# Layer 1 attention: the first batch's 24 row loads issued from GpSimd, the stores alone on SyncE

## The chip, the cores and the metric

The kernel runs on one core of one Trainium2 chip. The metric is the device time of one execution in microseconds (us). Three runs of the kernel before took 2128.52, 2128.54 and 2129.89 us; the median is 2128.54 us.

The engines are named as in the profile: PE (TensorE, matmuls), PEld (its weight loads), DVE (VectorE), ACT (ScalarE), POOL (GpSimd), SP (SyncE). SP computes nothing here, it issues DMA transfers and waits on semaphores. An engine executes its own instructions in order; a wait that isn't met holds up everything behind it on that engine. Transfers issued by SP go to one DMA queue (q1, "hardware_dynamic"), those issued by POOL to another (q0, "software_dynamic"). Both are served by the core's 16 DMA engines.

## The reference, cut to what matters

Two layers, each an attention block and an expert block with adaptive layer normalisation, on x of 2 batches x 1024 tokens x 256 columns. The change lies in layer 1's attention, a quadratic one without softmax, for 16 heads of 16 columns:

```
h = _layernorm(x, axis=-1) * (1 + ca) + sa
q = (hidden_states @ Wq.T).reshape(b, t, H, D)
k = (hidden_states @ Wk.T).reshape(b, t, H, D)
v = (hidden_states @ Wv.T).reshape(b, t, H, D)
q = _feature_map(q, gamma, beta)
k = _feature_map(k, gamma, beta)
q = q * D ** (-0.5)
attn = jnp.einsum('bqhd,bkhd->bhqk', q, k) ** 2
mask = jnp.tril(jnp.ones((t, t), dtype=bool))
attn = jnp.where(mask, attn, 0.0)
o = jnp.einsum('bhqk,bkhd->bqhd', attn, v)
z = jnp.sum(attn, axis=-1)
o = o / (jnp.swapaxes(z, 1, 2)[..., None] + EPS)
o = o.reshape(b, t, H * D)
return o @ Wo.T
```

`_feature_map` is a layer normalisation over the 16 columns of a head. Everything is float32; the kernel splits operands into a high part and a low remainder and multiplies these.

## The kernel before, in words

The program is written out by hand as one instruction list for each engine, with semaphores between them. Its order of stages: layer 0 attention for batch 0 and 1, layer 0 experts (39 slots of 128 tokens), layer 1 attention, layer 1 experts (4 rounds of 16 dense experts, the last 800 us).

In layer 1's attention `project_columns(1, b)` runs for batch 0 and then for batch 1, and only then `attend(1, 0)` works through both batches in eight groups of four heads. `project_columns` has, for each batch, eight units, in the order q and k of column half c=0, then q and k of c=1, each for token half h=0 and h=1; below, unit n means n = 0 to 7 in this order. For each unit PE makes a product of 128 columns x 512 tokens (L1935), ACT writes its high part to the staging tile `STGR` (L1197) and its square to `ON` (L1201), and DVE writes the low part to `STGR` (L1498). PE sums the squares (L2052, one unit's sum two units later). After unit 7 come three sums, the products for V (L1935 again, form WH,HTR) with PE's transposes of the sums between them (L2077), and DVE's scaling of V (L1512).

`STGR` has room for one q pair and one k pair of units. It doesn't hold the rows as `attend` needs them: there each head's 16 rows of high and low part must stand stacked in three row groups of 16 partitions of `Q`, `KA` or `KB`. The rearrangement goes through DRAM. `staged_out` stores a whole pair (128 partitions x 2 x 1024 elements, 1024 KB) to `qk_mem`, and `stacked_rows` reads it back with six loads of 256 KB, each into 16 partitions. There are eight stores (2 batches x 2 column halves x q, k) and 48 loads. In this text S1 to S8 are the stores in their order: S1 and S2 are q and k of batch 0, c=0; S3 and S4 of batch 0, c=1; S5 and S6 of batch 1, c=0; S7 and S8 of batch 1, c=1.

What sets the order around the change:

- ACT may write a unit to `STGR` only when the store that read that space has landed (`stg_out`). Units 4 and 5 of batch 1 wait for S5, units 6 and 7 for S6, units 0 and 1 of batch 1 for S3, units 2 and 3 for S4.
- All of these transfers are issued by SP, in one order: S1, S2, 12 loads of c=0, S3, S4, 12 loads of c=1, then S5 to S8. The 24 loads of batch 1 follow much later, when `attend` has freed the rows.
- The loads into `Q`, `KA`, `KB` wait for POOL's two memsets that zero `Q` (`q_zero`), and the first six of them for S1, the next six for S2.
- PE's first product of groups 0, 2, 4 and 6 of `attend` (L2131) waits for 12 loads each (`qk_rows`).
- ACT's first write to `PR` in `attend` waits for S7 and S8 (`staging_free`), since `STGR` lies in the same memory as `PR`.

POOL's list at this place is: 32 indirect loads into `Q` (L1067), the two memsets (L1072), then `mask(1, 0)`, which works on the tiles of `attend`.

Of the kernel before, what the change touches and what calls it, by code (L numbers as in the profile page):

```python
# [5 lines left out]
F32 = mybir.dt.float32  # L6
# [11 lines left out]
B = 2  # L18
# [4 lines left out]
HD = D // HN  # L23
NQ = 4
# [17 lines left out]
STK = 64  # L42
# [24 lines left out]
def adaln_kernel(nc, x, cT0, wmod0, wqkv0, bqkv0, wo0, bo0, wg, w1, w3, w2,  # L67
                 cT1, wmod1, wqkv1, wo1, gamma, beta, gw1, ew1, consts, out):
    ctx = ExitStack()
    with ctx:  # L70
# [3 lines left out]
        def tally(name):  # L74
            return Tally(sem(name))
# [7 lines left out]
        qk_mem = nc.dram_tensor("qk_mem", [B, 2, 2, P, 2, S], F32, kind="Internal").ap()  # L83
# [227 lines left out]
        stg_out = {what: tally(f"stg_out_{what}") for what in "qk"}  # L311
        sums_out = tally("sums_out")
        sums_tr = tally("sums_tr")
        qk_rows = [tally(f"qk_rows{n}") for n in range(2)]
        x_hat = tally("x_hat")
        scaled = tally("scaled")
        h_ready = tally("h_ready")
# [117 lines left out]
        for L, b in UNITS:  # L435
            if (L, b) == (0, 0):
                for what in ("ones", "KA", "KB"):
                    stage_init.plan((L, what))
                stage_init.plan((L, b), 6)
            elif L == 0:  # L440
                stage_init.plan((L, b), 6)
            for t in range(TB if L else 0):
                for what in (xn_ready, xn_tr, v_mm, v_ready):
                    what.plan((L, b, t))
            for what in (ht_raw, htt_hi, htt_lo) if L else ():
                for h in range(2):
                    for k in range(KC):
                        what.plan((L, b, h, k))
            for u in UNIT_PARTS if L else ():
                for what in (qk_mm, stg_hi, stg_lo, sq_ready, sum_mm):  # L450
                    what.plan((L, b) + u)
            if L:
                for what in (rk_ready, sums_out, sums_tr):
                    what.plan((L, b))
                for c in range(2):
                    qk_rows[c].plan((L, b), 16 * 12)
                    for what in "qk":
                        stg_out[what].plan((L, b, c), 16)
                continue
            for t in range(TB):  # L460
                qkv_done.plan((L, b, t))
                q_ready.plan((L, b, t))
                v_ready.plan((L, b, t))
                stage_hi.plan((L, b, t), 2)
                stage_lo.plan((L, b, t), 2)
                for what in ("q", "k"):
                    for h in range(2):
                        stk_tr.plan((L, b, t, what, h))
                for h in range(2):
                    stk_q.plan((L, b, t, h))  # L470
                    stk_ka.plan((L, b, t, h))
                    stk_kb.plan((L, b, t, h))
# [283 lines left out]
        class Links:  # L756
# [5 lines left out]
            def __call__(self, ins):  # L762
                self.n += 1
                ins.then_inc(self.sem, 1)
                self.eng.wait_ge(self.sem, self.n)

        def staging_free(eng, L, b):
            if L == 0:
                stk_ka.wait(eng, (L, b, TB - 1, 1))
                stk_kb.wait(eng, (L, b, TB - 1, 1))  # L770
                return
            for what in "qk":
                stg_out[what].wait(eng, (L, B - 1, 1))
            v_mm.wait(eng, (L, B - 1, TB - 1))
# [10 lines left out]
        def _(sp):  # L785
# [80 lines left out]
            def staged_out(L, b, c, what):  # L866
                stg_lo.wait(sp, (L, b, c, what, 1))
                sp.dma_start(qk_mem[b, c, "qk".index(what)],
                             STGR[:, "qk".index(what), :, :].bitcast(F32)).then_inc(stg_out[what].sem, 16)

            def stacked_rows(L, b, c, what):

                stg_out[what].wait(sp, (L, b, c))
                src = qk_mem[b, c, "qk".index(what)].rearrange("(p h d) n s -> h n d p s", p=4, h=2)
                for h in range(2):
                    dst = (Q if what == "q" else K[h])[STK * h:STK * h + 3 * HD, 4 * c:4 * c + 4, :].bitcast(F32)
                    for r, n in ((0, 0), (1, 0), (2, 1)) if what == "q" else ((0, 0), (1, 1), (2, 0)):
                        sp.dma_start(dst[HD * r:HD * r + HD], src[h, n]).then_inc(qk_rows[c].sem, 16)

            for c in range(2):  # L880
                staged_out(1, 0, c, "q")
                staged_out(1, 0, c, "k")
                sp.wait_ge(q_zero, c + 1)
                stacked_rows(1, 0, c, "q")
                stacked_rows(1, 0, c, "k")
            for c in range(2):
                staged_out(1, 1, c, "q")
                staged_out(1, 1, c, "k")
            for c in range(2):
                st_done.wait(sp, (1, 0, "st", 2 * c + 1, TB - 1, 3))  # L890
                stacked_rows(1, 1, c, "q")
                stacked_rows(1, 1, c, "k")


            st_done.wait(sp, LAST_ST)
# [24 lines left out]
        def _(pool):  # L920
# [149 lines left out]
            pool.wait_ge(g_used, T)  # L1070
            for c in range(2):
                pool.memset(Q[:, 4 * c:4 * c + 4, :].bitcast(F32), 0.0).then_inc(q_zero, 1)  # L1072
            mask(1, 0)

            x_new.wait(pool, ("A", 1, 1, TB - 1))
# [850 lines left out]
        def _(pe):  # L1926
# [172 lines left out]
            def attend(L, b):  # L2099
                for st in STEPS[L]:  # L2100
                    key = (L, b) + st
                    if L == 1 and st[0] == "st" and st[2:] == (0, 0) and st[1] % 2 == 0:
                        qk_rows[st[1] % NQ // 2].wait(pe, (L, st[1] // NQ))
                    if st[0] == "ont":
                        t = st[1]
                        on_ready.wait(pe, (L, b, "otr", NQ - 1, t // 4))
                        output_transposes_of(L, 0, t)
                    if st[0] == "prj":
                        t = st[1]
                        ont.wait(pe, (L, 0, t))  # L2110
                        free((L, 0, "prj", t))
                        output_product(L, 0, t, PS[:, bank[(L, 0, "prj", t)], 0:D])
                    if st[0] == "max":
                        max_products(L, b, st)
                    elif st[0] == "ms":
                        ms_ready.wait(pe, key)
                        free(key)
                        pe.transpose(PS[0:64, bank[key], 0:P], MS[:, :, :, :].rearrange("p j h i -> p (j h i)"),
                                     ident).then_inc(ms_tr.sem, 1)
                    elif st[0] == "st":  # L2120
                        _, g, k, j = st
                        if k == 0 and j == 0 and L == 0:
                            m_rows.wait(pe, (L, b, "ms", g))
                        free(key)
                        pair, keys = 2 * (g % NQ) + j // 2, K[j % 2]
                        for c in range(2):
                            lo, hi = max(k * P, 512 * c), 512 * (c + 1)
                            if lo >= hi:
                                continue
                            to = bank[key] + (c if k < 4 else 0)  # L2130
                            ins = pe.matmul(PS[:, to, lo - 512 * c:512], keys[:, pair, k * P:(k + 1) * P], Q[:, pair, lo:hi],  # L2131
                                            start=True, stop=True)
                        ins.then_inc(st_done.sem, 1)
                    elif st[0] == "pv":
                        _, g, k, c = st
                        p_mask.wait(pe, (L, b, "st", g, k, 3))
                        if g >= NQ:
                            v_moved.wait(pe, (L, 1, k))
                        if k == 0 and g:
                            o_evac.wait(pe, (L, b, "pv", g - 1, 4 * c + 3, c))  # L2140
                        lo, hi = max(k * P, 512 * c), 512 * (c + 1)
                        for j in range(4):
                            ins = pe.matmul(PS[32 * j:32 * j + HD + 1, 4 + c, lo - 512 * c:512], V[:, k, 4 * (g % NQ) + j, :],  # L2143
                                            PR[:, k % 2, j, lo:hi], start=k == 0, stop=k == 4 * c + 3,
                                            skip_group_check=True)
                        ins.then_inc(pv_done.sem, 1)
                    elif st[0] == "otr":
                        _, g, half = st
                        free(key)
                        o_evac.wait(pe, (L, b, "pv", g, 4 * half + 3, half))  # L2150
                        for a in range(4):
                            t = 4 * half + a
                            ins = pe.transpose(PS[:, bank[key], a * P:(a + 1) * P], OT[:, t * P:(t + 1) * P], ident)  # L2153
                        ins.then_inc(o_tr.sem, 1)
# [250 lines left out]
```

## Time and profile before

| | |
|---|---|
| median of 3 runs | 2128.54 us |
| profiled execution | 2129.07 us, of which the span is 2127.2 us |
| PE busy | 1837.0 us, 86% of the span |
| DVE, ACT, POOL busy | 60%, 30%, 26% |
| layer 1 `project_columns`, both batches | about 998 to 1100 us of the span |
| transfers in the stretch 1000 to 1105 us | 14.72 MB |

The profile is one execution, with its times counted from the start of the span. The rows further below come from it: the chain of work that ended last, the waits, the instructions of one engine in order of time (start, duration, engine, line, operation, output<-input, how many, and in brackets the idle time before and what ended it), the DMA view of a stretch, and a table of stretches. In the DMA view a stretch is cut in 40 equal slices: a digit is the busy share of the 16 DMA engines in tenths, and below it stands what they moved in GB/s.

### The profile page before, as it was taken

The page shows a single profiled execution, that of the slowest core. Times are in us where ns is not written, and L with a number is a line of the kernel's source. Part 1 is how long each engine was busy: PE and PEld are TensorE (multiplying, and loading weights), DVE is VectorE, ACT ScalarE, POOL GpSimd, SP SyncE. Part 2 cuts the span into 40 slices and gives each one's busy share as a digit, 9 for nine tenths or more (in the row PEclk, how much of TensorE's full clock was granted, in tenths as well). Part 3 has the DMA queues.
Part 4 walks back from the last instruction along what each step waited for, and adds up shares of the span by engine and source line. Part 5 has one row for each costly group of instructions (what it writes and reads, how often), then busy time and mean ns, then how long its engine had stood idle before and what let it go on. Part 6 is the DMA issues. An engine that isn't in the chain of part 4 may idle for free.

```text
span 2127.2 us, 30519 instructions
## 1 busy us (share of the span) xinstructions
PE 1837.0 (86%) x9786; PEld 1356.4 (64%) x9786; DVE 1278.3 (60%) x3055; ACT 633.1 (30%) x1126; POOL 559.0 (26%) x847
## 2 busy tenths in 40 slices
PE   4799878997189999972759997899999999999998
PEld 3655465545179889961434444588778877887886
DVE  7777257754623333348335556866676676667668
ACT  2446543564222222235326664300100020001000
POOL 5312351224636454024004443300001001100000
PEclk8889997997589999995979998899999999999999
DMA  9100000002323332021944501000000000000001
GB/s 364 56 3 2 2 1 2 2 4 67 124 84 118 100 101 67 31 90 42 172 105 54 66 1 45 20 30 20 20 20 30 20 11 30 20 30 12 29 10 40
DMA packets 62357, 108.85 MB, mean 51 GB/s; under 512 B 7444, under 2 KB 41750, under 8 KB 61208
## 3 DMA queue, kind: packets, MB, share of 16 engines
q1 hardware_dynamic: 55992, 82.32, 14.6%
q0 software_dynamic: 6240, 24.91, 3.7%
q8 instruction: 73, 1.20, 0.2%
q14 instruction: 52, 0.43, 0.1%
HBM read 69.33 MB, written 37.88 MB: 50 GB/s over the span
## 4 chain that ended last, share of the span: by engine, by line
PE 74%; DVE 14%; DMA 4%; issue 3%; ACT 3%; POOL 2%; SPq 0%; POOLq 0%; DVEq 0%; ACTq 0%
PE PS L1935 49%; PE PS L2131 7%; PE PS L2143 6%; PE PS L1977 4%; DMA qk_mem<-STGR 3%; POOL slot_mem L1036 2%; DVE MP L1522 1%; PE PS L2234 1%; DVE AC L1868 1%; ACT PR L1227 1%; PE PS L2028 1%; PE PS L1946 1%; PE PS L1981 1%; ACT KA L1158 1%; PE PS L2153 1%
## 5 line engine op out<-in xcount | busy, mean ns | idle before, releaser
L1868 DVE SCALAR_TENSOR_TENSOR AC<-PS,WP,AC 128x256 f32<-128x256 f32 x896 | 392.5, 479 | 204.8 <-PE PS L1935 199.6
L1935 PE MATMUL PS<-EH,XH 128*128 128x512 f32 x1024 | 410.0, 400 | 0.3
L1935 PE MATMUL PS<-EH,XL 128*128 128x512 f32 x1024 | 404.7, 395 | 0.0
L1935 PE MATMUL PS<-EL,XH 128*128 128x512 f32 x1024 | 404.4, 395 | 0.0
L1227 ACT ACTIVATE PR<-PS 128x1024 f32<-128x1024 f32 (+4 forms) x448 | 271.7, 653 | 204.3 <-PE PS L2131 202.5
L999 POOL TENSOR_SCALAR_AFFINE_SELECT PR<-PR 128x128 f32<-128x128 f32 x512 | 147.9, 294 | 448.9 <-ACT PR L1227 391.5
L1084 POOL TENSOR_TENSOR EL<-ER,EH 128x1024 fp32r<-128x1024 f32 x32 | 77.4, 2419 | 638.9 <-ACT EH L1318 638.9
L1522 DVE TENSOR_REDUCE MP<-PS 128x1 f32<-128x512 f32 (+3 forms) x384 | 196.4, 552 | 63.2 <-PE PS L1977 45.4
L1935 PEld LDWEIGHTS PS<-EH,XH 128*128 128x128 f32 x1024 | 193.0, 189 | 45.5 <-DVE AC L1868 2.0
L1935 PEld LDWEIGHTS PS<-EH,XL 128*128 128x128 f32 x1024 | 193.0, 188 | 45.4
L1935 PEld LDWEIGHTS PS<-EL,XH 128*128 128x128 f32 x1024 | 193.2, 189 | 42.3
L1318 ACT ACTIVATE EH<-ER 128x1024 fp32r<-128x1024 f32 x32 | 34.0, 1061 | 535.4 <-PE PS L1935 535.4
L1935 PE MATMUL PS<-WB,XTH 128*128 x624 | 182.6, 374 | 2.2 <-DVE XTL L1763 1.1
L2143 PE MATMUL PS<-PR,V 128*17 128x512 f32 (+3 forms) x1536 | 156.7, 495 | 3.2 <-POOL PR L999 3.2
L2131 PE MATMUL PS<-Q,KA 128*128 128x512 f32 (+3 forms) x384 | 131.1, 397 | 6.2 <-DVE PR L1598 4.9
L2131 PE MATMUL PS<-Q,KB 128*128 128x512 f32 (+3 forms) x384 | 126.9, 386 | 7.8 <-ACT PR L1227 5.9
L2131 PEld LDWEIGHTS PS<-Q,KA 128*128 128x128 f32 x384 | 65.0, 191 | 104.0 <-ACT PR L1227 57.0
L1935 PEld LDWEIGHTS PS<-WB,XTH 128*128 128x128 f32 x624 | 113.7, 189 | 18.0 <-issue 2.8
L1935 PE MATMUL PS<-WB,XTL 128*128 x312 | 114.7, 368 | 0.0
L1772 DVE TENSOR_TENSOR GG<-PS,SI 128x512 f32<-128x512 f32 x78 | 48.7, 625 | 100.7 <-PE PS L1935 100.7
L1935 PE MATMUL PS<-WB,HH 128*128 x546 | 103.1, 289 | 5.3 <-issue 3.6
L2131 PEld LDWEIGHTS PS<-Q,KB 128*128 128x128 f32 x384 | 65.9, 192 | 40.2 <-ACT PR L1227 24.6
(317 smaller groups left out, 2813.5 us busy)
## 6 DMA issues: line engine op xcount, KB each, us to landing
slot_mem<-OT SPq DMA_DIRECT2D x68, 256.0 KB, 3.2
ER<-in_ew SPq DMA_DIRECT2D x64, 256.0 KB, 2.8
R<-in_w POOLq DMA_DIRECT2D x12, 896.0 KB, 5.1
qk_mem<-STGR SPq DMA_DIRECT2D x8, 1024.0 KB, 15.3
Q<-qk_mem SPq DMA_DIRECT2D x24, 256.0 KB, 10.1
RW<-in_w POOLq DMA_DIRECT2D x6, 896.0 KB, 5.8
XT<-slot_mem SPq DMA_DIRECT2D x39, 128.0 KB, 2.0
slot_mem<-YO SPq DMA_DIRECT2D x39, 128.0 KB, 1.7
```

Of the source, the lines that this page charges most:

```text
L999: pool.affine_select(out=diag, in_=diag, compare_op=ALU.is_ge, fill=0.0, base=0, pattern=[[1, P]], channel_multiplier=-1).then_inc(p_mask. ...
L1036: pool.indirect_dma_start(slot_mem[:, :], bass.IndirectOffsetOnAxis(ap=IX[:, c, t:t + 1], axis=0), HF[:, t, :], None).then_inc(scattered, 16)
L1084: pool.tensor_tensor(EL[:, par, :, :, :], ER[:, par, :, :, :], EH[:, par, :, :, :].bitcast(F32), ALU.subtract).then_inc(er_lo, 1)
L1227: act.activation(PR[:, k % 2, j, k * P:S], src, ACT.Exp if L == 0 else ACT.Square, scale=1.0 if L else 0.25).then_inc(p_act.sem, 1)
L1318: act.activation(EH[:, par, :, :, :], ER[:, par, :, :, :], ACT.Copy).then_inc(er_hi, 1)
L1522: dve.tensor_reduce(MP[:, j, i, c:c + 1], PS[:, bank[key], 0:w], AX_X, ALU.max).then_inc(max_red.sem, 1)
L1772: dve.tensor_tensor(GG[:, c0:c0 + w], PS[:, 2 * h + 1, 0:w], SI[:, c0:c0 + w], ALU.mult).then_inc(up_gate, 1)
L1868: dve.scalar_tensor_tensor(out=acc, in0=PS[:, 2 + t % 4, e * D:(e + 1) * D], scalar=weights[:, t, e:e + 1], in1=acc, op0=ALU.mult, op1=ALU ...
L1935: ins = pe.matmul(out_, a, w, start=first and n == 0, stop=last and n == len(pairs) - 1, skip_group_check=True)
L1977: ins = pe.matmul(PS[:, to, 0:w], Q[:, pair, i * P:(i + 1) * P], keys[:, pair, c0:c0 + w], start=True, stop=not last, skip_group_check=True)
L2131: ins = pe.matmul(PS[:, to, lo - 512 * c:512], keys[:, pair, k * P:(k + 1) * P], Q[:, pair, lo:hi], start=True, stop=True)
L2143: ins = pe.matmul(PS[32 * j:32 * j + HD + 1, 4 + c, lo - 512 * c:512], V[:, k, 4 * (g % NQ) + j, :], PR[:, k % 2, j, lo:hi], start=k == 0, ...
```

## The change

The 24 loads of batch 0 move from SP's list to POOL's. The function `stacked_rows` gets the issuing engine as an argument and stands in front of the engines' blocks. SP then issues all eight stores in a row, each when its unit pair is ready, and after them batch 1's loads as before. POOL issues batch 0's loads behind its memsets and ahead of `mask(1, 0)`, and waits itself for S1 to S4. As batch 0's and batch 1's loads now come from different engines, each batch has semaphores of its own for them.

```diff
@@ -311,7 +311,7 @@
-        qk_rows = [tally(f"qk_rows{n}") for n in range(2)]
+        qk_rows = [[tally(f"qk_rows{b}_{n}") for n in range(2)] for b in range(B)]
@@ -453,7 +453,7 @@
-                    qk_rows[c].plan((L, b), 16 * 12)
+                    qk_rows[b][c].plan((L, b), 16 * 12)
@@ -764,6 +764,15 @@
+        def stacked_rows(eng, L, b, c, what):
+
+            stg_out[what].wait(eng, (L, b, c))
+            src = qk_mem[b, c, "qk".index(what)].rearrange("(p h d) n s -> h n d p s", p=4, h=2)
+            for h in range(2):
+                dst = (Q if what == "q" else K[h])[STK * h:STK * h + 3 * HD, 4 * c:4 * c + 4, :].bitcast(F32)
+                for r, n in ((0, 0), (1, 0), (2, 1)) if what == "q" else ((0, 0), (1, 1), (2, 0)):
+                    eng.dma_start(dst[HD * r:HD * r + HD], src[h, n]).then_inc(qk_rows[b][c].sem, 16)
@@ -868,28 +877,14 @@
-            for c in range(2):
-                staged_out(1, 0, c, "q")
-                staged_out(1, 0, c, "k")
-                sp.wait_ge(q_zero, c + 1)
-                stacked_rows(1, 0, c, "q")
-                stacked_rows(1, 0, c, "k")
-            for c in range(2):
-                staged_out(1, 1, c, "q")
-                staged_out(1, 1, c, "k")
+            for b in range(B):
+                for c in range(2):
+                    staged_out(1, b, c, "q")
+                    staged_out(1, b, c, "k")
             for c in range(2):
                 st_done.wait(sp, (1, 0, "st", 2 * c + 1, TB - 1, 3))
-                stacked_rows(1, 1, c, "q")
-                stacked_rows(1, 1, c, "k")
+                stacked_rows(sp, 1, 1, c, "q")
+                stacked_rows(sp, 1, 1, c, "k")
@@ -1070,6 +1065,10 @@
                 pool.memset(Q[:, 4 * c:4 * c + 4, :].bitcast(F32), 0.0).then_inc(q_zero, 1)
+            pool.wait_ge(q_zero, 2)
+            for c in range(2):
+                stacked_rows(pool, 1, 0, c, "q")
+                stacked_rows(pool, 1, 0, c, "k")
             mask(1, 0)
@@ -2100,7 +2099,7 @@
-                        qk_rows[st[1] % NQ // 2].wait(pe, (L, st[1] // NQ))
+                        qk_rows[st[1] // NQ][st[1] % NQ // 2].wait(pe, (L, st[1] // NQ))
```

SP's list before, from the last small load ahead of layer 1 to the first of batch 1's loads (L868 are the stores, L878 the loads):

```order
L802 DMA GB<-in_beta 128x16
L868 DMA qk_mem<-STGR 128x2048 x2
L878 DMA Q<-qk_mem 16x4x1024 x6
L878 DMA KA<-qk_mem 16x4x1024 x3
L878 DMA KB<-qk_mem 16x4x1024 x3
L868 DMA qk_mem<-STGR 128x2048 x2
L878 DMA Q<-qk_mem 16x4x1024 x6
L878 DMA KA<-qk_mem 16x4x1024 x3
L878 DMA KB<-qk_mem 16x4x1024 x3
L868 DMA qk_mem<-STGR 128x2048 x4
L878 DMA Q<-qk_mem 16x4x1024 x6
```

SP's list at the same place in the changed kernel (L877 are the stores, L774 batch 1's loads):

```order
L811 DMA GB<-in_beta 128x16
L877 DMA qk_mem<-STGR 128x2048 x8
L774 DMA Q<-qk_mem 16x4x1024 x6
L774 DMA KA<-qk_mem 16x4x1024 x3
L774 DMA KB<-qk_mem 16x4x1024 x3
```

The two groups of 12 loads are gone from between the stores; nothing else of SP's list has moved.

POOL's list in the changed kernel, from the memsets to the first tiles of `attend`, with the semaphores that a row waits for:

```order
L1067 MEMSET Q 128x4096 [waits g_used]
L1067 MEMSET Q 128x4096
L774 DMA Q<-qk_mem 16x4x1024 [waits stg_out_q,q_zero]
L774 DMA Q<-qk_mem 16x4x1024 x5
L774 DMA KA<-qk_mem 16x4x1024 [waits stg_out_k]
L774 DMA KA<-qk_mem 16x4x1024 x2
L774 DMA KB<-qk_mem 16x4x1024 x3
L774 DMA Q<-qk_mem 16x4x1024 [waits stg_out_q]
L774 DMA Q<-qk_mem 16x4x1024 x5
L774 DMA KA<-qk_mem 16x4x1024 [waits stg_out_k]
L774 DMA KA<-qk_mem 16x4x1024 x2
L774 DMA KB<-qk_mem 16x4x1024 x3
```

In the kernel before, these memsets are followed at once by the first AFFINE_SELECT of `mask(1, 0)`; now 24 DMA issues with four waits stand between the two.

## Rows read from the trace of the kernel before

**Rows 1.** The page's chain that ended last, its shares of the span by line
```profile
PE PS L1935 49%; PE PS L2131 7%; PE PS L2143 6%; PE PS L1977 4%; DMA qk_mem<-STGR 3%; POOL slot_mem L1036 2%; DVE MP L1522 1%; PE PS L2234 1%; DVE AC L1868 1%; ACT PR L1227 1%; PE PS L2028 1%; PE PS L1946 1%; PE PS L1981 1%; ACT KA L1158 1%; PE PS L2153 1%
```
**Rows 2.** The waits of 1040 to 1100 us: who waited for whom, total, times, longest
```profile
ACT STGR L1197 <- DMA qk_mem<-STGR: 30.7, 3, 26.2
```
**Rows 3.** The chain that ended last, 960 to 1110 us: start, duration, what
```profile
1022.22 25.69 DMA qk_mem<-STGR
...
1054.10 25.31 DMA qk_mem<-STGR
```
**Rows 4.** SP's DMA issues in order of time, 960 to 1150 us
```profile
1010.23 4.25 SPq L868 DMA_DIRECT2D qk_mem<-STGR  x2
1014.58 3.91 SPq L878 DMA_DIRECT2D Q<-qk_mem  x6
...
1022.22 2.56 SPq L868 DMA_DIRECT2D qk_mem<-STGR  x2
...
1054.10 33.92 SPq L868 DMA_DIRECT2D qk_mem<-STGR  x4
...
1146.18 2.67 SPq L878 DMA_DIRECT2D Q<-qk_mem  x6
```
**Rows 5.** The DMA view of 1000 to 1105 us, 40 slices of 2.6 us
```profile
DMA  0000849999999999999899999999996273600000
GB/s 0 0 0 0 350 200 265 167 114 115 120 119 115 126 120 120 147 415 356 106 139 119 119 117 125 123 117 120 161 428 281 97 303 144 256 6 0 0 0 0
...
Q<-qk_mem SPq DMA_DIRECT2D x12, 256.0 KB, 10.9
```
**Rows 6.** ACT in order of time, 985 to 1110 us
```profile
1008.15 0.69 ACT L1197 ACTIVATE STGR<-PS,BC 128x512 fp32r<-128x512 f32 x1 [0.96 <-PE PS L1935]
...
1014.65 0.69 ACT L1197 ACTIVATE STGR<-PS,BC 128x512 fp32r<-128x512 f32 x1 [1.31 <-PE PS L1935]
...
1022.96 0.68 ACT L1201 ACTIVATE ON<-PS,BC 128x512 f32<-128x512 f32 x1
...
1048.00 0.69 ACT L1197 ACTIVATE STGR<-PS,BC 128x512 fp32r<-128x512 f32 x1 [4.22 <-DMA qk_mem<-STGR]
...
1079.50 0.69 ACT L1197 ACTIVATE STGR<-PS,BC 128x512 fp32r<-128x512 f32 x1 [26.23 <-DMA qk_mem<-STGR]
...
1081.22 0.70 ACT L1201 ACTIVATE ON<-PS,BC 128x512 f32<-128x512 f32 x1
...
1100.95 4.54 ACT L1227 ACTIVATE PR<-PS 128x1024 f32<-128x1024 f32 x5 [14.06 <-PE PS L2131]
```
**Rows 7.** PE in order of time, 1000 to 1102 us
```profile
1002.99 0.77 PE L1935 MATMUL PS<-HTR,WH 128*128 128x512 f32 x1 [1.49 <-DVE HTR L1492]
...
1024.95 0.39 PE L1935 MATMUL PS<-WH,HTR 128*128 128x256 f32 x1
...
1041.77 0.48 PE L1935 MATMUL PS<-HTR,WH 128*128 128x512 f32 x1 [1.46 <-DVE HTR L1492]
...
1088.32 0.38 PE L1935 MATMUL PS<-WH,HTR 128*128 128x256 f32 x1
...
1100.18 0.73 PE L2131 MATMUL PS<-Q,KA 128*128 128x512 f32 x2 [0.52 <-DVE VR L1512]
```
**Rows 8.** Stretches: us, busy of PE, PEld, DVE, ACT, POOL, clock, DMA share, GB/s
```profile
1062.00:1070.00 8.00, 0.00 (x0) 0.00 (x0) 0.00 (x0) 0.00 (x0) 0.00 (x0) 0.50 1.03 119
```
**Rows 9.** POOL in order of time, 900 to 1125 us
```profile
978.45 1.03 POOL L1067 DMA_INDIRECT Q<-slot_mem,IX  x1 [0.30 <-issue]
986.26 6.99 POOL L1072 MEMSET Q<- 128x4096 f32 x2 [6.79 <-DVE GT L1808]
1102.05 0.29 POOL L999 TENSOR_SCALAR_AFFINE_SELECT PR<-PR 128x128 f32<-128x128 f32 x1 [108.80 <-ACT PR L1227]
```
**Rows 10.** POOL's direct loads of R: duration of an issue in ns, and issue to landing
```profile
L1028 POOL DMA_DIRECT2D R<-in_w x12: 727/752/802, 592.4 to 799.9; - x12
...
DMA to landing us min/median/max: 4.9/5.1/5.4
```

More of the change, by code:

```diff
@@ L869, in staged_out @@
                              STGR[:, "qk".index(what), :, :].bitcast(F32)).then_inc(stg_out[what].sem, 16)
[L871 to L878, printed above, removed]
-            for c in range(2):
-                staged_out(1, 0, c, "q")
-                staged_out(1, 0, c, "k")
-                sp.wait_ge(q_zero, c + 1)
-                stacked_rows(1, 0, c, "q")
-                stacked_rows(1, 0, c, "k")
-            for c in range(2):
-                staged_out(1, 1, c, "q")
-                staged_out(1, 1, c, "k")
+            for b in range(B):
+                for c in range(2):
+                    staged_out(1, b, c, "q")
+                    staged_out(1, b, c, "k")
             for c in range(2):
                 st_done.wait(sp, (1, 0, "st", 2 * c + 1, TB - 1, 3))
-                stacked_rows(1, 1, c, "q")
-                stacked_rows(1, 1, c, "k")
+                stacked_rows(sp, 1, 1, c, "q")
+                stacked_rows(sp, 1, 1, c, "k")
             st_done.wait(sp, LAST_ST)
```

## The prediction

> **What bounds the kernel now.** I read the page first, and in it the chain that ended last. TensorE's lines lead it, but one entry is no engine: the stores of the staging tile take 3% of the span [rows 1], which is about 64 us of 2127. Then the chain in order of time around them: it has two long pieces, 25.69 us from 1022.22 and 25.31 us from 1054.10, each a wait for a store [rows 3]. The first begins with S3's issue, the second with S5's [rows 4]. The view of waits says who stood still: ScalarE's writes to the staging tile, 30.7 us in three waits [rows 2], of which ScalarE's own rows show two: 4.22 us before unit 0 of batch 1 at 1048.00 (for S3) and 26.23 us before unit 4 at 1079.50 (for S5) [rows 6]. All else stands still with it: in 1062 to 1070 us no engine has an instruction, and the granted clock there is 0.50, 1.2 GHz [rows 8], while the DMA engines are fully busy [rows 8].
>
> The question is then why a 1 MB store needs 25 us. S1, with an idle queue, was issued at 1010.23 and had landed when the first load was issued at 1014.58 [rows 4]: 4.35 us. The DMA view shows two speeds at full occupation: plateaus of 114 to 126 GB/s and single slices of 415 and 428 GB/s [rows 5]. The plateaus follow the 12 loads, the peaks the stores. S3 is issued at 1022.22 right behind 12 loads on one queue, and S5 at 1054.10 behind the next 12 [rows 4]. Twelve loads are 12 x 262,144 bytes = 3.15 MB, at 118 GB/s 26.6 us. That is the wait: the stores stand in line behind loads that nobody needs yet, since attend's first product comes at 1100.18 [rows 7].
>
> **The two prices.** A store of 1.05 MB at 415 GB/s occupies the engines for 2.5 us; the rest of the 4.35 us, 1.8 us, is issue and receipt. A row of a store is 8 KB and a row of a load 4 KB, so at these speeds one row occupies one of 16 engines for 16 x 8192 / 415e3 = 0.32 us and 16 x 4096 / 118e3 = 0.56 us. A store has 128 rows, 8 for each engine; a load has 4 for each.
>
> **The change part by part.** SP loses 24 issues and the waits between them, and keeps eight stores, each issued when its units are ready. POOL gains 24 issues. Their cover: POOL ends its memsets at 993.25 and has nothing until 1102.05 [rows 9]. An issue of a direct load on POOL takes 752 ns, for a load of four times the rows [rows 10]; 24 of them are at most 18 us. The first six wait for S1, the next for S2 and so on, as on SP; the last can't be issued before S4 lands. Behind POOL's issues stands mask, needed around 1077, so the issues cost nothing. The semaphores per batch cost nothing, the number of waits is unchanged. Batch 1's loads start from attend's own progress (1146.18 for the first [rows 4]) and move with it.
>
> On ScalarE, S3 is now issued at its own time. S1 followed ScalarE's write of unit 1 (1008.15) by 2.1 us [rows 4, 6]; batch 0's units come about 2.6 us apart, so S3 (unit 5) goes out near 1019.4 instead of 1022.22 and S4 near 1024.5. Even at 8.8 us (below) they land by 1036, before batch 1's first product starts at 1041.77 [rows 7]. The 4.2 us wait is gone.
>
> For batch 1 I take batch 0's rhythm, which met no wait: from the first product at 1002.99 [rows 7] it is 5.2 us to unit 1's write, 11.7 us to unit 4's (1014.65), 20.7 us to the end of unit 7's square (1022.96 + 0.68) [rows 6], and 22.0 us to the first product for V (1024.95) [rows 7]. Put on 1041.77: unit 1's write 1046.9, S5's issue 1049.0, unit 4's write 1053.4, V's first product 1063.7. In the profile now V's first product of batch 1 is at 1088.32 [rows 7]. So:
>
> - Upper end, the stores are not held up by the loads: S5 lands at 1049.0 + 4.35 = 1053.35, just in time. The gain is 1088.32 - 1063.7 = 24.6 us.
> - Lower end, the two queues take turns row by row and their times add: 8 x (0.56 + 0.32) = 7.0, with 1.8 a store takes 8.8 us. S5 lands at 1057.8. S6 is issued 3.9 us after S5 (S2 against S1: 1010.23 + 4.25 is the second's end [rows 4]) but its rows start when S5's end, 1056.0; it lands at 1064.8. Units 6 and 7 then take four back-to-back ScalarE instructions, 2.4 us (1079.50 to 1081.92 [rows 6]), and V's first product follows 1.3 us later: 1068.5. The gain is 19.8 us.
>
> The sum of both is in the same currency, the shift of V's first product. Behind it the stretch to attend is the same work as now. I take 23 us, nearer the upper end: a 4 KB load row takes longer than an 8 KB store row, so what slows it isn't the DMA engine but something the loads share among themselves, and a load row should shorten while neighbours carry store rows. The trace has no stretch with both kinds on two queues, so both ends stay in the range.
>
> What is late next? Three things. ScalarE's first write to PR waits for S7 and S8; at the lower end S8 is issued at 1068, its rows start at 1070.0 and it lands at 1078.8, against 1100.95 - 19.8 = 1081.2 for that write [rows 6]: 2.4 us of cover. At the upper end the cover is larger. The 12 loads of c=0 must land by 1077; at 27 us from 1015 plus two stores they have by 1048. The 12 of c=1 are needed where group 2 starts, 1146 now [rows 4] and 1123 then. All 24 take 53 us of the engines, with six stores 68 us: done by 1084.
>
> The sum: span 2127.2 - 23 = 2104.2 us; the profiled execution took 1.9 us more than its span and 0.5 us more than the median, so 2105.6 us.
>
> **The rivals.**
>
> 1. The loads keep the engines all the same: per turn the loads' queue gives more than one row. With two rows per turn a store takes 8 x 1.44 + 1.8 = 13.3 us; S5's rows end at 1060.5 and S6 lands at 1073.8, V starts at 1077.5, the gain is 10.8 us: 2117.8. For it speaks that nothing in the trace excludes it. Chance 0.08.
>
> 2. The change doesn't do what it says: the DMA engines serve in order of arrival, or hand the loads out a whole transfer or more at a time. All 24 loads are then ahead of S5. From 1014.6 they need 53 us, with 2.5 for S2 and 5 for S3 and S4, to 1075.1; S5 lands at 1079.4 as now, S6 at 1082, V starts at 1085.6: 2.7 us gained, 2125.9. For it: both queues use the same 16 engines, which are full [rows 5]. Against it: the wait is one of order, not of volume, unless the order is kept. Chance 0.10.
>
> 3. Slower: POOL's queue carries one load after the other, each to its landing. The 24 loads must land by 1146 or group 2's product waits: from 5.5 us per load on, (1146 - 1014.6) / 24, the kernel gets slower. At 6.5 us they end at 1170.6, 24 us late: 2153. For it: a load on SP's queue took 10.9 us to land [rows 5], though with others ahead of it. Against: an 896 KB load of POOL lands in 5.1 us [rows 10], and one of 256 KB should take less. Chance 0.04.
>
> The forecast keeps 0.78.
>
> On rival 2 the Trainium skill has a rule (DMA: Bandwidth & Descriptors, Issuing engines are not separate DMA queues): transfers of any issuing engine end up on the same 16 engines, and issuing from several saves only sequencer time. Taken by the letter it gives rival 2's time. The same page (Queues, rings and completion order) says that each DMA engine goes round robin over the queues that have work, packet by packet, which gives the forecast's turns; it also calls 9 to 17 descriptors a typical packet, and by that an engine would hand out two or more whole loads per turn, again near rival 2. No row here shows two loaded queues at once, so none of this is settled by the trace.
>
> **How the numbers follow.** The likeliest case has its own range: 24.6 us gained with some earlier products is 2103, 19.8 us gained is 2109. Eight in ten want more than its 0.78, so the range reaches to rival 1: 2102 to 2118. A measurement of this kernel can tell about 0.2%, 4.3 us, from no change. Faster by more: the forecast, rival 1 and a little of rival 2 between them, 0.88. Within: the rest of rival 2, 0.08. Slower: rival 3, 0.04.
>
> **What the changed profile would show.** The chain's share of the stores falls from 3% to about 1% or less, and ScalarE's wait for them from 30.7 us to under 10. The DMA view loses its 118 GB/s plateaus in favour of mixed slices above 150 GB/s. Group 0's first product stands near 1077 instead of 1100.18, and the stretch from it to the end is as long as now. POOL's 24 issues stand between 1014 and 1050. I'm wrong if S5 still needs 20 us or more (rivals 1 and 2), if that first product is ended by a load, or if group 2's first product waits for one (rival 3).

## The result, and the profile of the changed kernel

The changed kernel takes 2111.54 us (median of 4 runs, 2110.15 to 2113.29). The kernel before, run beside it, has a median of 2129.22 us over 4 runs. The ratio is 0.9917, 95% interval 0.9900 to 0.9934: 0.8% faster, with no change outside the interval, by 17.7 us where 23 was forecast. The time lies in the prediction's whole range of 2102 to 2118 us, but above the 2103 to 2109 of its likeliest case. The profiled execution has a span of 2110.4 us against 2127.2, 16.8 us less.

The page's chain, its shares by line: the stores fall from 3% [rows 1] to 1%.

```profile
PE PS L1934 50%; PE PS L2130 7%; PE PS L2142 6%; PE PS L1976 4%; POOL slot_mem L1031 1%; DVE MP L1521 1%; PE PS L2233 1%; DVE AC L1867 1%; ACT PR L1226 1%; PE PS L2027 1%; PE PS L1945 1%; PE PS L1980 1%; DMA qk_mem<-STGR 1%; ACT KA L1157 1%; PE PS L1960 1%
```

The waits of 1040 to 1100 us: ScalarE's waits for stores are halved, 15.0 us where there were 30.7 [rows 2].

```profile
ACT STGR L1196 <- DMA qk_mem<-STGR: 15.0, 2, 12.8
```

The chain that ended last (start, duration, what) keeps one long piece instead of two [rows 3]. It begins with S5's issue, now at 1046.20:

```profile
1046.20 15.87 DMA qk_mem<-STGR
```

ScalarE in order of time. Units 0 to 3 of batch 1 no longer wait for a store (unit 0 did, 4.22 us [rows 6]); unit 4 waits 12.84 us for S5 instead of 26.23, and unit 6 2.16 us for S6.

```profile
1044.12 0.69 ACT L1196 ACTIVATE STGR<-PS,BC 128x512 fp32r<-128x512 f32 x1 [1.38 <-PE PS L1934]
...
1048.05 0.69 ACT L1196 ACTIVATE STGR<-PS,BC 128x512 fp32r<-128x512 f32 x1 [1.30 <-PE PS L1934]
...
1062.15 0.69 ACT L1196 ACTIVATE STGR<-PS,BC 128x512 fp32r<-128x512 f32 x1 [12.84 <-DMA qk_mem<-STGR]
...
1066.73 0.69 ACT L1196 ACTIVATE STGR<-PS,BC 128x512 fp32r<-128x512 f32 x1 [2.16 <-DMA qk_mem<-STGR]
```

PE in order of time: the first product of batch 1, its first product for V, and the first of attend. They stood at 1041.77, 1088.32 and 1100.18 [rows 7].

```profile
1039.59 0.47 PE L1934 MATMUL PS<-HTR,WH 128*128 128x512 f32 x1 [1.46 <-DVE HTR L1491]
...
1071.15 0.39 PE L1934 MATMUL PS<-WH,HTR 128*128 128x256 f32 x1
...
1082.93 0.74 PE L2130 MATMUL PS<-Q,KA 128*128 128x512 f32 x2 [0.52 <-DVE VR L1511]
```

V's first product has moved by 17.2 us and attend's by 17.25. The stage itself, from batch 0's first product to attend's first, took 97.2 us (1002.99 [rows 7] to 1100.18) and now takes 80.4 (1002.56 to 1082.93). That is 16.8 us less, as much as the span lost, so the whole gain lies in this stage. What precedes it is 0.4 us shorter in this execution and what follows it 0.45 us longer.

POOL in order of time: the 24 issues in four groups, then mask, which waits for ScalarE and not for them. They were covered by POOL's idle time of [rows 9], and none took longer than 0.6 us.

```profile
1013.62 3.12 POOL L774 DMA_DIRECT2D Q<-qk_mem  x6 [20.81 <-DMA qk_mem<-STGR]
1017.49 1.50 POOL L774 DMA_DIRECT2D KA<-qk_mem  x3 [0.74 <-DMA qk_mem<-STGR]
1018.98 1.50 POOL L774 DMA_DIRECT2D KB<-qk_mem  x3
1035.74 2.99 POOL L774 DMA_DIRECT2D Q<-qk_mem  x6 [15.26 <-DMA qk_mem<-STGR]
1040.37 1.50 POOL L774 DMA_DIRECT2D KA<-qk_mem  x3 [1.64 <-DMA qk_mem<-STGR]
1041.86 1.50 POOL L774 DMA_DIRECT2D KB<-qk_mem  x3
1084.80 0.29 POOL L994 TENSOR_SCALAR_AFFINE_SELECT PR<-PR 128x128 f32<-128x128 f32 x1 [41.45 <-ACT PR L1226]
```

The DMA view of 1000 to 1105 us, to be read beside [rows 5]:

```profile
DMA  0002779999999999999999999989100000000000
GB/s 0 0 0 100 300 300 201 137 130 126 137 317 343 384 195 128 123 130 120 133 123 189 378 364 329 151 325 396 50 0 0 0 0 0 6 0 0 0 0 0
DMA packets 3076, 14.74 MB, mean 140 GB/s; under 512 B 512, under 2 KB 512, under 8 KB 2048
```

The plateaus of slow slices haven't gone. There are still two, four slices of 126 to 137 GB/s from about 1018 on and six of 120 to 133 from about 1039 on, and S5 was issued inside the second, at 1046.20. A window cut to just that piece, from S5's issue to 1056, shows how the two queues share. It counts packets by queue. Those under 512 bytes mark the ends of transfers: the view above has 512 of them for its 32 transfers, one for each of the 16 engines. The others are rows.

```profile
DMA packets 375, 1.22 MB, mean 124 GB/s; under 512 B 78, under 2 KB 78, under 8 KB 375
...
q0 software_dynamic: 375, 1.22, 104.6%
```

For 9.8 us after its issue not one row of S5 moves: all 375 packets belong to the loads. 297 of them are rows, 18.6 for each of the 16 engines. S5's first row starts at 1056.26 and its last ends at 1060.92. From 1056 to 1062 the picture is another:

```profile
q1 hardware_dynamic: 182, 1.36, 71.7%
q0 software_dynamic: 184, 0.61, 28.2%
```

Now packets go one for one, and the load rows are much shorter: 0.61 MB are 149 rows of 4 KB in 28.2% of 16 x 6 us, 0.18 us each. The 1.36 MB of the stores are 166 rows of 8 KB in 71.7%, 0.41 us each. In the window 1048 to 1055 only load rows moved, 214 of them, and took 0.55 us each:

```profile
DMA packets 264, 0.88 MB, mean 125 GB/s; under 512 B 50, under 2 KB 50, under 8 KB 264
...
q0 software_dynamic: 264, 0.88, 104.7%
```

S5's 15.9 us are 10.1 us to its first row, 4.7 us of taking turns and 1.1 us to the landing.

S3 met the same, behind c=0's loads. It was issued at 1018.20, and this is the window from there to 1028.2:

```profile
DMA packets 393, 1.30 MB, mean 130 GB/s; under 512 B 76, under 2 KB 76, under 8 KB 393
...
q0 software_dynamic: 393, 1.30, 104.5%
```

That is 317 load rows, 19.8 for each engine, and no row of S3, which landed after 17.3 us. S4 landed at 1040.09, where the forecast had both by 1036. ScalarE didn't feel it, since it writes units 0 and 2 of batch 1 at 1041.50 and 1045.48, but POOL could issue c=1's loads only from 1035.74 and 1040.37 on.

### The profile page after: what moved, and what is told of

It reads as the page before. It is cut to its first block, busy times and chain, and to the rows that moved or that the text cites. A ratio compares the mean times of both kernels' runs of the same rounds, so it can differ in the third digit from the quotient of the medians.

```text
span 2110.4 us, 30518 instructions
## 1 busy us (share of the span) xinstructions
PE 1835.1 (87%) x9786; PEld 1354.2 (64%) x9786; DVE 1279.1 (61%) x3055; ACT 632.8 (30%) x1126; POOL 569.6 (27%) x871
## 4 chain that ended last, share of the span: by engine, by line
PE 76%; DVE 14%; issue 3%; ACT 3%; POOL 2%; DMA 2%; SPq 0%; POOLq 0%; DVEq 0%; ACTq 0%
PE PS L1934 50%; PE PS L2130 7%; PE PS L2142 6%; PE PS L1976 4%; POOL slot_mem L1031 1%; DVE MP L1521 1%; PE PS L2233 1%; DVE AC L1867 1%; ACT PR L1226 1%; PE PS L2027 1%; PE PS L1945 1%; PE PS L1980 1%; DMA qk_mem<-STGR 1%; ACT KA L1157 1%; PE PS L1960 1%
## 5 line engine op out<-in xcount | busy, mean ns | idle before, releaser
L1317 ACT ACTIVATE EH<-ER 128x1024 fp32r<-128x1024 f32 x32 | 34.0, 1061 | 535.7 <-PE PS L1934 535.7
L2130 PEld LDWEIGHTS PS<-Q,KB 128*128 128x128 f32 x384 | 65.9, 192 | 40.3 <-ACT PR L1226 24.6
```

The costliest lines, as they stand in the source:

```text
L1317: act.activation(EH[:, par, :, :, :], ER[:, par, :, :, :], ACT.Copy).then_inc(er_hi, 1)
```

## The experiments

The theory after this reading, called "lead": a transfer on one queue waits until about 19 rows per engine of the other queue's transfers, taken in by the engines already, have moved (or all of them, where there are fewer). The rivals were that something else limits batch 1, that the delay is a fixed time, that one of the two queues is favoured, and that the second queue, not the order, brought the gain. e1 to e4 ran on one chip and e5 to e8 on another, each set beside the kernel before, so times are compared by their ratio to it.

**e1: the loads of c=1 behind the stores.** POOL keeps c=0's 12 loads, SP issues c=1's behind S8.

```diff
-            for c in range(2):
-                stacked_rows(pool, 1, 0, c, "q")
-                stacked_rows(pool, 1, 0, c, "k")
+            stacked_rows(pool, 1, 0, 0, "q")
+            stacked_rows(pool, 1, 0, 0, "k")
...
+            sp.wait_ge(q_zero, 2)
+            stacked_rows(sp, 1, 0, 1, "q")
+            stacked_rows(sp, 1, 0, 1, "k")
```

> Changed kernel with one edit: batch 0's 12 loads of c=1 are issued by SP behind the last store instead of by POOL. Theory (lead): in the changed kernel S5 was late because load rows that the DMA engines had already taken in had to move first (10 us without one store row), and c=1's loads are those rows. Without them S5 lands 4 to 5 us after its issue, ScalarE's 15.0 us of waits for stores shrink to under 2, V's first product of batch 1 comes near 1061 instead of 1071.2, and the time is near 2101 to 2102, about 10 us less than the changed kernel (ratio to before about 0.987). Rival (something else limits batch 1, such as the stores among themselves): S5 still takes over 10 us and the time stays near 2111. Risk: c=1's loads start at 1061 and need 27 us, so they land by 1092, well before group 2 at about 1118; if they are late, group 2's first product shows it.

Measured: 2104.76 us against 2128.83 for before, ratio 0.9886 (0.9869 to 0.9904). ScalarE waits for no store at all. Its row for unit 4, and the DMA view of 1040 to 1060 us, 0.5 us a slice, with the stores' median time to landing:

```profile
1050.79 0.69 ACT L1198 ACTIVATE STGR<-PS,BC 128x512 fp32r<-128x512 f32 x1 [1.31 <-PE PS L1936]
```

```profile
DMA  9640000000000089989000989790000069799300
GB/s 123 90 66 8 8 0 0 0 0 0 0 0 0 0 360 426 459 328 508 17 0 0 442 344 508 295 492 33 0 0 0 0 262 508 295 508 377 148 0 0
...
qk_mem<-STGR SPq DMA_DIRECT2D x3, 1024.0 KB, 3.9
```

Three bursts of five to six slices are S5 to S7, with almost nothing between them; they landed 3.9 us (median) after their issue. V's first product comes at 1061.09 (expected 1061), attend's at 1073.79. The ratio expected, 0.987, lies in the interval, though the time is 3 us above the 2101 to 2102 expected. The first rival fell: without these loads batch 1's units meet no wait but that for PE's own products.

**e2: one queue, new order.** All on SP: S1, S2, c=0's loads, S3 to S8, c=1's loads.

```diff
+            sp.wait_ge(q_zero, 2)
+            stacked_rows(sp, 1, 0, 0, "q")
+            stacked_rows(sp, 1, 0, 0, "k")
+            for b, c in ((0, 1), (1, 0), (1, 1)):
+                staged_out(1, b, c, "q")
+                staged_out(1, b, c, "k")
+            stacked_rows(sp, 1, 0, 1, "q")
+            stacked_rows(sp, 1, 0, 1, "k")
```

> All transfers on SP's queue as before the change, only the order is new: S1, S2, 12 loads of c=0, S3 to S8, then 12 loads of c=1. It tells order from queue. Theory (order is what counts): S3 still waits behind c=0's loads and lands near 1047.9, S5 has an idle queue and lands 4 to 5 us after an issue near 1051; V's first product of batch 1 near 1066, the time near 2106, faster than the changed kernel with its second queue by about 5 us. Rival (the second queue itself is what brought the 17 us): the time is near before's, 2126 or more.

Measured: 2108.07 us, ratio 0.9898 (0.9882 to 0.9915). The one wait left is S3's behind c=0's loads, in the waits of 1040 to 1100 us:

```profile
ACT STGR L1198 <- DMA qk_mem<-STGR: 5.5, 1, 5.5
```

The rival fell: one queue brings about as much as the change did with two, 21 us by the medians against 17.7. That it brings more isn't shown, as the interval overlaps with the changed kernel's (0.9900 to 0.9934). In the profiles, first product to attend's first is 77.1 us here (1006.50 to 1083.63), 80.4 and 78.4 in two executions of the changed kernel (the first and e7's), and 72.7 and 69.9 in two of e1's kernel (e1 and e8), so the spread of 2 to 3 us between executions is as large as the difference. V's first product came at 1071.77 and not near 1066, 3.9 us of which is that this execution began the stage later.

**e3: one load of c=1 in flight.**

```diff
+                    if b == 0 and c == 1:
+                        k = 6 * "qk".index(what) + 3 * h + r
+                        if k >= 1:
+                            eng.wait_ge(qk_rows[b][c].sem, 16 * k)
```

> Changed kernel, but POOL waits for each of batch 0's c=1 loads to land before it issues the next, so at most one load (4 rows for each DMA engine) is queued when S5 is issued. Theory (lead of queued rows): S5's first row starts at most 2.2 us later than on an idle queue and S5 lands near 1054 instead of 1062.1, the time is near 2103 to 2105. Rival (a fixed delay of some 10 us for a store whenever the other queue is in use): S5 lands near 1062 as in the changed kernel and the time stays near 2111. The 12 loads take 4 to 6 us each and end by 1110, before group 2 needs them.

Measured: 2125.56 us, ratio 0.9981 (0.9971 to 0.9991), not 2103 to 2105. The part on S5 came out: ScalarE's wait for it is 2.57 us.

```profile
1057.56 0.69 ACT L1200 ACTIVATE STGR<-PS,BC 128x512 fp32r<-128x512 f32 x1 [2.57 <-DMA qk_mem<-STGR]
```

Attend's first product stands at 1078.44, 71.8 us after batch 0's first (1006.67), 0.9 us sooner than in e1. What I had left out is who stands behind POOL's new waits. Its last issue comes at 1099.36, mask follows, and PE's next product waits for it 16.26 us (chain, then PE in order of time):

```profile
1099.36 0.51 POOL KB L778
...
1099.87 1.04 POOL PR L998 x4
```

```profile
1100.95 1.05 PE L2146 MATMUL PS<-PR,V 128*17 128x512 f32 x4 [16.26 <-POOL PR L998]
```

So the run speaks for the lead by its stores: S5's first row starts 1.35 us after its issue, with 55 load rows in between, 3.4 for each engine. It loses the time again on POOL. e6 tests that.

**e4: the queues exchanged.** POOL issues the eight stores, SP the loads.

```diff
+                        stg_lo.wait(pool, (1, b, c, what, 1))
+                        pool.dma_start(qk_mem[b, c, a], STGR[:, a, :, :].bitcast(F32)).then_inc(stg_out[what].sem, 16)
```

> Changed kernel with the two queues exchanged: POOL issues the eight stores, SP batch 0's 24 loads (and batch 1's). Theory (lead of the queue that has work first, whichever it is): S5 again shows 10 us without a store row and lands 14 to 18 us after its issue, the time is near 2111. Rival (the software queue is served ahead of the hardware queue): the stores, now on the software queue, land in 5 to 9 us and the time is near 2103.

Measured, one run: 2113.96 us (near 2111 expected). S5, issued by POOL at 1048.81, releases ScalarE at 1064.64, after 15.8 us; in the changed kernel it was 15.9.

```profile
1064.64 0.69 ACT L1197 ACTIVATE STGR<-PS,BC 128x512 fp32r<-128x512 f32 x1 [12.99 <-DMA qk_mem<-STGR]
```

From 1049 to 1059 only the loads' queue moves, here q1: 312 rows, 19.5 per engine.

```profile
DMA packets 391, 1.28 MB, mean 128 GB/s; under 512 B 79, under 2 KB 79, under 8 KB 391
...
q1 hardware_dynamic: 391, 1.28, 105.1%
```

Neither queue is favoured. But the loads have the lead in both runs, so this alone doesn't tell whether it belongs to the queue that has work first or to loads. The changed kernel's first load of c=0 settles it. It was issued at 1013.62, behind S2 (1013.05), and from there to 1016.5 all that moves is S2's 128 rows and three small packets:

```profile
DMA packets 131, 1.05 MB, mean 364 GB/s; under 512 B 3, under 2 KB 3, under 8 KB 3
...
q1 hardware_dynamic: 131, 1.05, 96.6%
```

The load's first row starts at 1016.67, 3.05 us after its issue; in e3, where a load was issued with no store under way (at 1050.96), it was 1.21 us. So a load waits in the same way for a store's 8 rows per engine. The transfer that has work first has the lead, on either queue and in either direction.

**e5: wide rows.** c=1's loads write 64 partitions, one row each; c=1's contents in Q and K are then not the right ones.

```diff
+                    if b == 0 and c == 1:
+                        wide = (Q if what == "q" else K[h])[STK * h:STK * h + STK, 4 * c + r, :].bitcast(F32)
+                        rows = qk_mem[b, c, "qk".index(what), STK * h:STK * h + STK, n, :]
+                        eng.dma_start(wide, rows).then_inc(qk_rows[b][c].sem, 16)
+                        continue
```

> Changed kernel, but batch 0's 12 loads of c=1 write into 64 partitions each (64 rows of 4 KB, one for each partition) instead of into 16 (4 rows for each). Same bytes, rows, count and queue; what lands in Q and K is not what attend needs, so this run leaves out the right contents of c=1. Theory (a load is slow because only 16 partitions are written, and a store waits for the rows that the engines have taken in): these loads move at twice the rate or more (over 220 GB/s instead of 125), and S5 lands within 8 us of its issue instead of 15.9. Rival A (slow because of the source rows in DRAM): still about 125 GB/s, S5 as before. Rival B (the delay is a fixed 10 us): the rate rises but S5 still takes about 14 us if loads are under way when it is issued.

Measured, one run: 2109.63 us. S5, issued at 1046.83, lands 10.6 us later. From its issue to 1052.5 only loads move:

```profile
DMA packets 381, 1.24 MB, mean 219 GB/s; under 512 B 78, under 2 KB 78, under 8 KB 381
...
q0 software_dynamic: 381, 1.24, 105.0%
```

That is 303 rows, 18.9 per engine, in 5.7 us: the same number as in the changed kernel in three fifths of the time. So the lead is not a fixed time, and rival B fell. The loads run at 219 GB/s against 124 with rows of the same size and number, so it isn't the rows in DRAM as such that make them slow (rival A), and the narrow destination is the likely cause. One thing more changed with the edit, the order in which the rows are read from DRAM; that it has no part in the rate isn't shown. I had expected over 220 GB/s, which was just missed, and a landing within 8 us, which was missed because I hadn't added the 5 us of turns and receipt behind the lead.

**e6: e3 with POOL free in time.** Only the six loads into Q wait for landings.

```diff
-                        if k >= 1:
+                        if 1 <= k <= 5:
```

> The kernel of e3, but POOL waits for landings only between the six loads into Q of c=1; the six into KA and KB are issued freely behind them. Theory for e3's 2125 us: S5 was early (5.7 us from issue to landing) but POOL stood in its own waits until 1099 and mask came 20 us late. Here POOL is free near 1073, before attend's first tile near 1079, so the time is 2104 to 2107. Rival (serving loads one by one costs elsewhere, for instance group 2 waits for c=1's loads): the time stays above 2115.

Measured: 2104.19 us (2098.84 to 2104.37), ratio 0.9880 (0.9863 to 0.9896), as expected. ScalarE's wait for S5 is 2.48 us, POOL's last issues are done at 1068.4, and mask waits for ScalarE again:

```profile
1049.21 0.69 ACT L1200 ACTIVATE STGR<-PS,BC 128x512 fp32r<-128x512 f32 x1 [2.48 <-DMA qk_mem<-STGR]
```

```profile
1066.92 1.50 POOL L778 DMA_DIRECT2D KB<-qk_mem  x3
...
1071.87 0.29 POOL L998 TENSOR_SCALAR_AFFINE_SELECT PR<-PR 128x128 f32<-128x128 f32 x1 [3.46 <-ACT PR L1230]
```

Between e3 and e6 only six waits of POOL differ, and they are worth 21 to 22 us (25.6 us gained here against before, 3.3 in e3).

**e7 and e8: the changed kernel and e1's again, side by side.** No edit to either.

> The changed kernel again, unchanged, beside e8 on one chip. Both theories: as before, ratio to the kernel before near 0.992.

> The kernel of e1 again, beside e7 on one chip, to measure what c=1's loads behind the stores are worth against the changed kernel. Theory: 0.3 to 0.5% less time than e7 (6 to 10 us). Rival (e1's gain over the changed kernel is a difference of chips): equal to e7.

Measured: 2112.84 us, ratio 0.9922 (0.9907 to 0.9937), and 2103.77 us, ratio 0.9880 (0.9862 to 0.9899). The intervals don't meet; the medians are 9.1 us apart, 0.43%, within the 6 to 10 us expected, and the rival (a difference of chips) fell. The version with c=1's loads behind the stores beats both kernels. In e7's profile the load rows were faster than in the changed kernel's first one, 0.49 us each against 0.54 on average, and S5 landed after 14.6 us instead of 15.9, again with 19.4 load rows per engine between its issue and its first row.

## Why the prediction held, and where it was off

**The bound and the wait.** Right. What stood in the way were stores queued behind loads that nobody needed yet. e1 and e2 show it from both sides: without c=1's loads ahead S5 lands in 3.85 us, with two queues (e1) and with one (e2).

**What the edits cost.** Right. POOL's issues are covered, batch 1's loads moved with attend (1128.95, was 1146.18), PR's first write and group 2 wait for no transfer.

**The size.** The term that was mis-sized is the store's time beside a loaded queue. I priced S5 between 4.35 us (not held up) and 8.8 us (row for row, times added); it took 15.9, and S3 and S4 took 17.3 and 16.7. V's first product came at 1071.15, where the two ends were 1063.7 and 1068.5, and the gain there was 17.2 us where 23 was taken from 19.8 to 24.6. The working assumed that turns begin when the store is issued. They begin some 19 rows per engine later, which is 9.8 us at 0.53 us a row. The trace of before couldn't show that, having no two loaded queues at once. That the range held the time is in part luck: the likeliest case's own 2103 to 2109 missed it, and the rest was there for the first rival, which gave the loads more than their share by another mechanism. For the same reason three of the signs named beforehand missed: ScalarE's wait is 15.0 us and not under 10, the slow plateaus stayed, and group 0's first product stands at 1082.93 and not near 1077.

**The turns.** Once begun, they went packet for packet, and a load row shrank from 0.55 us to 0.18 beside store rows, as the forecast had argued from a 4 KB row being slower than an 8 KB one; e5 supports the cause, the narrow destination. Part of that was paid back, as a store row took 0.41 us there and 0.32 alone (e1: S5's rows, 0.318 us on average). Eight turns of 0.18 + 0.41 us are 4.7 us, and so long S5's rows took, where the lower end had 7.0 for them. The Trainium skill gives the cause in its page SBUF — State Buffer (Door 1: The DMA port swizzle): bandwidth depends on how many of 16 ports the partitions reach, and 16 partitions reach 4 of them. As estimates from that page's asymptote of 27.2 GB/s a port, 4 ports give 109 GB/s, where the trace has 124 and the measurement stands, and the 8 ports for 64 partitions give 218, where e5's trace has 219.

**The rivals.** Rival 1 (two load rows per turn, 13.3 us for S5, 2117.8 us) was wrong in kind: the packets after 1056 go 182 to 184. Rival 2 (order of arrival) was wrong as a whole and right for the first 19 rows. Of the Trainium skill's two rules in DMA: Bandwidth & Descriptors, the round robin is what the trace shows after the lead, and the lead itself is in neither. Two or more whole loads per turn, which the prediction worked out from the same page, didn't show once turns had begun: S5's first 16 rows, one for each engine, start between 1056.2 and 1056.75, and the next 0.75 us brings 16 packets of the loads beside 10 of the stores. Rival 3 fell: POOL's 24 loads went out in two groups of 12, each group in flight together, and landed 7.3 to 27.4 us after their issue, the last at 1070.21.

**Open.** Why it is about 19 rows isn't settled, and that the engines had taken these rows in beforehand is a picture of it; what the runs show is the count. From the issue to the store's first row the traces with a loaded second queue give 19.1 to 19.9 load rows per engine for S5 (the changed kernel, e4, e5, e7) and 18.2 to 19.9 for S3 (these and e1, e3, e6, e8). On idle engines a store's first row starts 0.82 us after its issue from SP (1.1 to 1.2 from POOL), and without that way of its own some 17 to 18 rows are ahead of it, in e4's S3 15. All these rows were of 4 KB, so whether rows, descriptors or bytes are counted is open too.

## What to carry to other kernels

Order beats queues: a transfer that something waits for must be issued before bulk that nobody needs yet, and a second queue gives only part of that (17 to 18 us here, where the order gave 21 on one queue and 24 to 26 on two). Before a transfer is moved to a second queue, ask what is already under way in the first: in this kernel it was some 19 rows per engine at the row's own duration, then turns. And a wait added to an engine is priced by what stands behind it in that engine's list: six waits of POOL turned a gain of 25.6 us into one of 3.3.

## What the runs showed of the hardware that I hadn't expected

- A store of 1 MB issued while the other queue had a backlog moved no row for 9.8 to 10 us at 0.51 to 0.53 us a row, and for 5.7 us at 0.30 us a row; 18.6 to 19.5 rows per engine moved first in each case. With at most one load in flight ScalarE waited 2.5 us for the store, with no load not at all. A load issued 0.6 us behind a store on the other queue moved no row until that store's 8 rows per engine had.
- A 4 KB row into one of 16 partitions costs an engine 0.55 us while all engines carry such rows, and 0.18 us when half the rows are stores, which then take 0.41 us instead of 0.32.
- A load issued by POOL occupied it for 0.51 us at 64 rows, and 0.75 us for the larger loads of R [rows 10].
